# Expert stages: gates spread over the partitions by DMA through DRAM, and GpSimd multiplying by them in the last stage

### What does this kernel compute?

```python
# first expert layer (stage moe0): hidden size 256, one shared expert beside the 8
rw = softmax(x @ Wr); topw, topi = top_k(rw, 2); topw = topw / sum(topw)
mask = sum(one_hot(topi, 8) * topw[..., None])
h = gelu(einsum('bsd,edf->bsef', x, W1p) + b1p)
priv = einsum('bsef,efd->bsed', h, W2p) + b2p
out = gelu(x @ W1s + b1s) @ W2s + b2s + einsum('bsed,bse->bsd', priv, mask)
# last expert layer (stage moe1): hidden size 170, no shared expert
for e in range(8):
    hh = silu(flat @ w1[e].T) * (flat @ w3[e].T)
    out = out + weights[:, e:e + 1] * (hh @ w2[e].T)
```

### What was edited?

The gate matrices of 0s and 1s, the three bf16 parts of the gates and of the moe0 down bias, and TensorE's gate products are gone. The turn now transposes fp32 gates and its result goes to a DRAM scratch by DMA; for each unit with a gate, the SP queue reads one row of 4 KB from there into all 128 partitions of one of 5 buffers (4 in moe0), with two transfers where a tile holds two experts. The turn comes 3 units ahead of the first unit of its block in moe1, 1 unit in the count of moe0. In moe1 GpSimd multiplies by the gates, beside its residual; in moe0 VectorE still does, from SBUF instead of PSUM. The bias product of moe0 is in fp32.

```diff
-        nb, k = divmod(b - 2 - shared, per_block)
-        if k == 0 and 0 <= nb < blocks:
+        nb, k = divmod(b - 3 + early, per_block)
+        if k == 0 and 0 < nb < blocks:
             steps.append(("turn", nb, 0))
+        elif b == 2 + shared:
+            steps.append(("turn", 0, 0))
...
+def gate_pieces(k, size, gated):
+    if not gated:
+        return [(0, P, k)]
+    owner = [min((k * P + p) // size, NE - 1) for p in range(P)]
+    edges = [p for p in range(P) if p == 0 or owner[p] != owner[p - 1]] + [P]
+    return [(lo, hi, owner[lo]) for lo, hi in zip(edges, edges[1:])]
...
+    EARLY, GB = (3, 5) if gated else (1, 4)
...
-        gate_part = sb("gate_part", [P, 3, T, E], BF16)
-        gate_cols = sb("gate_cols", [P, T, C], BF16)
-        gate_t = sb("gate_t", [2 * C, N], BF16)
+        gate = sb("gate", [P, 2, SUB * B, C])
+        gate_t = sb("gate_t", [2 * C, 2, QB])
+        gate_wide = sb("gate_wide", [P, GB, B, QB])
...
+        def weigh(eng, n):
+            m = gates_to(n)
+            eng.wait_ge(hid_ready, TPU * (n + 1))
+            eng.wait_ge(wide_in[(m - 1) % GB], 16 * loads_to[m - 1])
+            tile = hid[:, n % HB, :, :, :]
+            eng.tensor_tensor(tile, tile, gate_wide[:, (m - 1) % GB, :, :].unsqueeze(1).broadcast_to([P, TPU, B, QB]),
+                              ALU.mult).then_inc(weighted, 1)
...
+                for nb in range(NB):
+                    sp.wait_ge(gate_in, nb + 1)
+                    for a in range(B):
+                        sp.dma_start(scratch[nb * NE:(nb + 1) * NE, a * QB:(a + 1) * QB],
+                                     gate_t[a * C:a * C + NE, nb % 2, :]).then_inc(gate_out, 16)
+                    sp.wait_ge(gate_out, 16 * B * (nb + 1))
+                    for k, ranges in enumerate(pieces):
+                        m = nb * len(pieces) + k
+                        if m >= GB:
+                            sp.wait_ge(weighted, m - GB + 1)
+                        for lo, hi, e in ranges:
+                            sp.dma_start(gate_wide[lo:hi, m % GB, :, :].rearrange("p b q -> p (b q)"),
+                                         scratch[nb * NE + e:nb * NE + e + 1, :].broadcast_to([hi - lo, B * QB])
+                                         ).then_inc(wide_in[m % GB], 16)
+                    if out is not None and nb:
+                        store(nb - 1)
...
-                            mm = pe.matmul(gate_ps[:, a, :], pick[half(a, GK), k - shared, :], gate_t[half(a, GK), cols],
-                                           start=True, stop=True)
-                        mm.then_inc(gate_mm, 1)
...
-                                pe.matmul(o_ps[half(a), :], b2_rows[half(a, GR), :], gate_t[half(a, GR), cols],
+                                pe.matmul(o_ps[half(a), :], b2[half(a, E), :], gate_t[half(a, E), nb % 2, :],
...
+                if gated:
+                    summed = None
+                    for step, n, i in steps:
+                        if step == "gate":
+                            weigh(pool, n)
+                            if summed is not None:
+                                add_residual(summed)
+                                summed = None
+                        elif step == "fin":
+                            summed = n
+                    add_residual(summed)
...
-                        tile = hid[:, n % HB, :, :, :]
-                        dve.tensor_tensor(tile, tile, gate_ps[:, :, :].unsqueeze(1).broadcast_to([P, TPU, B, QB]),
-                                          ALU.mult).then_inc(weighted, 1)
+                        if not gated:
+                            weigh(dve, n)
```

More of the change, by code:

```diff
@@ L1225, in _, with moe_steps @@
                         dve.reciprocal(rec[:, :, :], heads[:, :, :, C]).then_inc(rec_ready, 1)
-GATE_PARTS, BIAS_PARTS = (0, 0, 0, 1, 1, 2), (0, 1, 2, 0, 1, 0)
 LATE_LOGITS = 2
-def moe_steps(per_block, shared):
+def moe_steps(per_block, shared, early):
     blocks = N // QB
@@ L1272, in __init__ @@
         wr, w1, w2 = sb("router", [2 * C, NE]), sb("w1", [2 * C, per, 2, P]), sb("w2", [P, HT, C])
-        pick, rank = sb("pick", [2 * C, per - shared, P], BF16), sb("rank", [P, NE])
+        rank = sb("rank", [P, NE])
         b1 = None if gated else sb("b1", [P, HT])
-        b2 = None if gated else sb("b2", [NE + shared, 2, C])
-        self.tensors = wr, w1, w2, pick, rank, b1, b2
+        b2 = None if gated else sb("b2", [2 * C, C])
+        self.tensors = wr, w1, w2, rank, b1, b2
         self.router_in, self.w_in = sem("router_in"), sem("w_in")
@@ L1281, in __init__ @@
         self.router += [(rank[:, :], t["rank"].broadcast_to([P, NE]))]
-        self.rest = [] if gated else [(b1[:, :], source("b1")), (b2[:, 0, :], source("b2"))]
-        self.rest += [(w1[half(a), :, :, :], source("w1")) for a in range(2)]
-        self.rest += [(pick[half(a), :, :], source("pick")) for a in range(2)] + [(w2[:, :, :], source("w2"))]
+        self.rest = [] if gated else [(b1[:, :], source("b1"))]
+        self.rest += [] if gated else [(b2[a * C:a * C + NE + shared, :], source("b2")) for a in range(2)]
+        self.rest += [(w1[half(a), :, :, :], source("w1")) for a in range(2)] + [(w2[:, :, :], source("w2"))]
         self.loads = len(self.rest)
@@ L1292, in load, with moe_stage @@
             sp.dma_start(dst, src).then_inc(self.w_in, 16)
-def moe_stage(nc, name, H, XT, ident, identb, weights, size, shared, gated, denom_eps, residual=None, out=None):
+def moe_stage(nc, name, t, H, XT, ident, weights, size, shared, gated, denom_eps, residual=None, out=None):
     E = NE + shared
@@ L1302, in moe_stage @@
     HB = 8 if gated else 6
[L1303 to L1306, removed]
+    EARLY, GB = (3, 5) if gated else (1, 4)
+    steps = moe_steps(PER, shared, EARLY)
+    pieces = [gate_pieces(k, size, gated) for k in range(PER - shared)]
+    loads_to = [0] * (NB * (PER - shared))
+    for m in range(NB * (PER - shared)):
+        loads_to[m] = (loads_to[m - GB] if m >= GB else 0) + len(pieces[m % (PER - shared)])
+    scratch = t[name + "gates"]
     gates_to = lambda n: n // PER * (PER - shared) + max(n % PER - shared + 1, 0)
@@ L1311, in moe_stage @@
         sem = stage_semaphores(nc, ctx, name)
[L1312 to L1315, removed]
-        gate_part = sb("gate_part", [P, 3, T, E], BF16)
-        gate_cols = sb("gate_cols", [P, T, C], BF16)
-        gate_t = sb("gate_t", [2 * C, N], BF16)
+        wr, w1, w2, rank, b1, b2 = weights.tensors
+        gate = sb("gate", [P, 2, SUB * B, C])
+        gate_t = sb("gate_t", [2 * C, 2, QB])
+        gate_wide = sb("gate_wide", [P, GB, B, QB])
         logits = sb("logits", [P, T, NE])
@@ L1325, in moe_stage @@
         up = [ps(f"up{i}", [P, B, QB]) for i in range(2)]
-        gate_ps = ps("gate_ps", [P, B, QB])
+        logits_ps = ps("logits_ps", [P, B, QB])
         o_ps = ps("o_ps", [P, QB])
@@ L1332, in moe_stage @@
         first_centred, rest_centred = sem("first_centred"), sem("rest_centred")
-        exp_ready, cols_zero, first_cols = sem("exp_ready"), sem("cols_zero"), sem("first_cols")
+        exp_ready, cols_zero = sem("exp_ready"), sem("cols_zero")
         cols_ready, turned, gate_in = sem("cols_ready"), sem("turned"), sem("gate_in")
-        b2_step, b2_in = sem("b2_step"), sem("b2_in")
+        gate_out, wide_in = sem("gate_out"), [sem(f"wide_in{i}") for i in range(GB)]
         up_mm, act_done, hid_ready = sem("up_mm"), sem("act_done"), sem("hid_ready")
-        gate_mm, weighted, down_mm = sem("gate_mm"), sem("weighted"), sem("down_mm")
+        weighted, down_mm = sem("weighted"), sem("down_mm")
         o_copied, fin_mm, fin_read, mixed = sem("o_copied"), sem("fin_mm"), sem("fin_read"), sem("mixed")
@@ L1341, in moe_stage @@
         fin = fin_ps[:, :].rearrange("p (s b c) -> p s b c", s=SUB, b=B)
-        turned_ps = fin_ps[:, :].bitcast(BF16)
         by_tile = lambda x: x.rearrange("p (b t) c -> p t b c", b=B)
-        first_ps, later_ps = (gate_ps[:, 0, :], gate_ps[:, 1, :]), (o_ps, fin_ps)
+        first_ps, later_ps = (logits_ps[:, 0, :], logits_ps[:, 1, :]), (o_ps, fin_ps)
         late = [SUB + i * (NT - SUB) // LATE_LOGITS for i in range(LATE_LOGITS + 1)]
@@ L1374, in gating @@
                 ranks = rank[:, :].unsqueeze(1).broadcast_to([P, SUB * B, NE])
-                whole, rest, part = gate[:, rows, :], gate_rest[:, rows, :], [gate_part[:, i, rows, :] for i in range(3)]
+                whole = gate[:, nb % 2, :, 0:NE]
                 def first_max(src, largest):
@@ L1412, in gating @@
                 yield
[L1413 to L1416, removed]
+                eng.wait_ge(cols_zero, 1 + shared)
+                if nb >= 2:
+                    eng.wait_ge(turned, nb - 1)
+                eng.tensor_tensor(whole, p, oh, ALU.mult).then_inc(cols_ready, 1)
                 yield
[L1418 to L1428, removed]
+        def weigh(eng, n):
[5 more added lines that the diff above has]
```

(73 more changed lines are left out.)

### Where does the old version spend its time?

One profiled execution on the slowest core, in us unless ns is written; L12 is line 12 of the kernel. 1 busy time (PEld: TensorE's weight loads), 2 busy tenths in 40 slices (PEclk: granted clock), 3 DMA queues, 4 the chain that ended last, 5 costly groups with the idle time before them and its releaser, 6 DMA issues. The chain is left out here.

```text
span 2753.2 us, 36691 instructions
## 1 busy us (share of the span) xinstructions
PE 2494.4 (91%) x14204; PEld 985.1 (36%) x14204; DVE 1735.8 (63%) x3011; ACT 1286.6 (47%) x1505; POOL 911.1 (33%) x746
## 2 busy tenths in 40 slices
PE   7489999999999599997868899999999998689998
PEld 3233333333333343332645433333333332243332
DVE  6655454544444346666656688998888881068886
ACT  1323333333434355553335676666666666533332
POOL 5247777777777400000248820000000000200000
PEclk9689999999999789999877999999999999969999
DMA  2000000000000100000000000000000000010000
GB/s 68 18 1 1 1 1 1 1 1 1 1 1 1 30 1 1 1 0 11 1 10 1 1 1 1 1 1 1 1 1 1 1 1 1 1 32 9 8 5 12
DMA packets 12083, 16.10 MB, mean 6 GB/s; under 512 B 5414, under 2 KB 9451, under 8 KB 11603
## 3 DMA queue, kind: packets, MB, share of 16 engines
q1 hardware_dynamic: 11910, 13.76, 1.8%
HBM read 11.35 MB, written 2.20 MB: 5 GB/s over the span
## 5 line engine op out<-in xcount | busy, mean ns | idle before, releaser
L1207 DVE TENSOR_REDUCE at_mx<-at_max_ps 128x1 f32<-128x512 f32 (+3 forms) x1152 | 669.4, 638 | 141.1 <-PE at_max_ps L1059 88.8
L1136 ACT ACTIVATE at_probs<-at_exp_ps 128x1024 f32<-128x1024 f32 (+3 forms) x576 | 523.9, 951 | 266.2 <-PE at_exp_ps L1081 205.7
L664 POOL TENSOR_TENSOR at_total<-at_total,at_probs 128x1024 f32<-128x1024 f32 x224 | 528.7, 2360 | 123.9 <-ACT at_probs L616 106.4
L711 DVE CUSTOM_DVE_ANT_0 at_with_bias<-at_max_ps,at_spread 128x1024 bf16<-128x1024 f32 x256 | 313.2, 1223 | 332.5 <-PE at_max_ps L533 332.5
L616 ACT ACTIVATE at_probs<-at_exp_ps 128x1024 f32<-128x1024 f32 x256 | 262.4, 1025 | 395.4 <-PE at_exp_ps L562 388.5
L1059 PE MATMUL at_max_ps<-at_KT,at_QT 96*128 96x512 bf16 (+3 forms) x1152 | 368.8, 369 | 4.5 <-DVE at_mx L1207 3.8
L1081 PE MATMUL at_exp_ps<-at_QT,at_KT 99*128 99x512 bf16 (+3 forms) x1152 | 332.8, 366 | 7.7 <-ACT at_probs L1136 5.0
L1471 PE MATMUL moe_up<-XT,moe_w 64*128 64x512 f32 x1280 | 334.8, 639 | 0.5 <-ACT moe_hidden L1552 0.4
L1614 DVE TENSOR_TENSOR moe_hidden<-moe_hidden,moe_gate_ps 128x1024 f32<-128x1024 f32 (+1 forms) x152 | 253.2, 1666 | 114.6 <-ACT moe_hidden L1552 103.2
L1096 PE MATMUL at_o_ps<-at_probs,at_V 128*32 128x512 f32 (+3 forms) x2304 | 288.6, 573 | 11.8 <-ACT at_probs L1136 11.6
L1179 POOL TENSOR_TENSOR at_heads<-at_heads,at_rec 128x1024 f32<-128x1024 f32 x16 | 30.4, 1902 | 742.3 <-DVE at_rec L1225 742.2
(11 more groups left out here) (290 smaller groups left out, 2732.1 us busy)
## 6 DMA issues: line engine op xcount, KB each, us to landing
inv_rows<-x_rows_dram SPq DMA_DIRECT2D x8, 264.0 KB, 7.5
inv_chan<-x_chan_dram SPq DMA_DIRECT2D x4, 512.0 KB, 6.7
out_dram<-U SPq DMA_DIRECT2D x16, 128.0 KB, 1.8
moe_w<-moe_w_dram SPq DMA_DIRECT2D x3, 576.0 KB
moe_w<-moe_w_dram SPq DMA_DIRECT2D x2, 704.0 KB
at_QT<-at_nm_turned SPq DMA_DIRECT2D x48, 4.0 KB, 1.7
at_k_exp_rows<-at_k_exp_rows_dram SPq DMA_DIRECT2D x1, 396.0 KB
at_q_rows<-at_bias_part SPq DMA_DIRECT2D x12, 32.0 KB
```

What stands on the lines that cost most here:

```text
L664: pool.tensor_tensor(block_sum, block_sum, probs[:, n % PROBS, :, :], ALU.add).then_inc(total_step, 1)
L711: dve.tensor_tensor_reduce(with_bias[:, :], max_ps[:, :, :].rearrange("p a q -> p (a q)"), spread[:, start:start + 1024], 1.0, LOWEST, ALU ...
L1136: act.activation(probs[:, units % PROBS, :, c0:QB], exp_ps[slot % 2][:, :, c0:QB], ACT.Exp, scale=HD ** -0.5).then_inc(slot_done, 1)
L1207: dve.tensor_reduce(mx[:, n % 2, h * SUB + s, c:c + 1], max_ps[maxes % MAX_BUFS][:, 0:keys], AX.X, ALU.max).then_inc(max_read, 1)
```

### How fast was the old version?

| what | before |
|---|---|
| median of 3 runs (lowest to highest) | 2751.48 us (2746.02 to 2754.95) |
| profiled execution, its own time | 2754.88 us |
| its span | 2753.2 us |
| busy: TensorE, VectorE, ScalarE, GpSimd | 2494.4, 1735.8, 1286.6, 911.1 us |
| moe0: first and last Gelu start | 968.4 and 1280.6 us |
| moe1: first and last VectorE product of the up tiles start | 2436.7 and 2735.6 us |
| granted TensorE clock from 2450 us to 2550 us | 0.98 |

### What happened to the run time?

Change in run time: +2.8%.

| | before | after |
|---|---|---|
| median (lowest to highest) | 2748.75 us (2744.51 to 2754.95, 4 runs) | 2824.58 us (2820.81 to 2833.02, 4 runs) |
| ratio, 95% interval | | 1.0278 (1.0246 to 1.0311) |
| moe0: its first weight load to the first load of the next stage | 934.07 to 1297.82, 363.8 us | 935.48 to 1279.14, 343.7 us |
| moe1: its first weight load to the end of the span | 2407.18 to 2753.2, 346.0 us | 2381.05 to 2824.8, 443.8 us |
| one block of moe0, from one gate copy to the next | 1104.37 to 1142.81, 38.4 us | 1093.19 to 1130.13, 36.9 us |

The kernel is 76 us slower. The two stages went opposite ways: moe0 lost 20.1 us and moe1 gained 97.7 us. (The stretch between them, whose instructions are the same, took 1109.4 us before and 1101.9 us after; in the profiles of this study it lies between 1100.6 and 1109.4 us, so these 7 us are not the change's.)

What follows compares the result with a forecast made beforehand. The prediction took TensorE to bound both expert stages. Savings of 20, 20 and 8 us less costs of 14 and 8 made about 26 us less: 2724 us, range 2698 to 2752.

Steps and rivals of the forecast that it cites:

- the transfers would keep up with 512 KB in 2.9 us: Gate transfers: 512 KB each unit in 2.9 us needs about 180 GB/s; transfers of that size ran among 258 to 389 GB/s.
- GpSimd stays off the path: moe1: GpSimd's fp32 multiplication of 128x1024 takes 2.36 us, under 2.9 us, with some three units before the down product.
- the gate products hold TensorE for 0.31 us a unit: moe1's gate pair takes 0.31 of 3.14 us; removing it from 88 moe1 and 64 moe0 units saves 27 and 20 us.
- the loop through VectorE: moe1: the next second up product needs VectorE's multiplication, holding a unit near 2.9 us, so moe1 gives about 20 us.
- 8 us more in moe1: moe1: VectorE no longer multiplies by gates and its gate arithmetic stops delaying its other multiplication; perhaps 8 us more saved.
- fp32 turns and bias pairs: Turns, and bias pairs in moe0, become fp32: each costs at most some 0.6 us more, about 14 us in all 24.
- the trip through DRAM costs 3 to 5 us: Each stage's start: a DRAM trip costs 3 to 5 us, twice; 4 or 5 buffers cover it at each block's start.
- the terms of the sum: Both stages: 20 + 20 + 8 - 14 - 8, about 26 us less.
- The way to a slower kernel that was named: moe1: one DRAM row read 128 times at some 140 GB/s; 0.6 us more in 88 units, about 2790 us; slower: chance 0.15.

### Why was the prediction wrong?

The main cause of the measured outcome: in moe1 the wide gates (rows of gates, each read from DRAM into the partitions that it multiplies) are read in ranges of rows that follow the experts' bounds, and some of these ranges are carried by two of the 16 DMA engines. For stretches of every block the transfers ran at 49 to 53 GB/s with a busy share of 0.12 to 0.13, where moe0, whose transfers have 128 rows, had slices at up to 281 GB/s. For ranges of 82 and 46 rows this was shown alone: with the tiles of moe0 read as 82 and 46 rows the kernel took 3218.34 us, and as 80 and 48 rows 2829.96 us. That ranges of 86 and 38 rows do the same was not shown apart; the four come to 252 rows of 4 KB in a block, by estimate 20 us at 52 GB/s. One transfer of wide gates took 16.49 us to land (that it stood behind others in the same engines is likely, but not shown), TensorE's down products waited 96.0 us for GpSimd, whose gates were late, and a block of moe1 went from 36.9 to 48.4 us. With the ranges cut so that the larger part has a multiple of 16 rows, and nothing else changed, the kernel fell from 2824.58 to 2750.52 us. The gates' trip through DRAM made it dearer: with that trip alone left out of moe1 and the ranges kept, the kernel took 2779.22 us.

Point by point:

- That the transfers would keep up with 512 KB in 2.9 us, as transfers of 512 KB had run among 258 to 389 GB/s: this is the step that failed. The rate was read from transfers of 128 rows and put on ranges of other sizes. It held for moe0, whose tiles are whole. Cutting the ranges gave 74 us back.
- That GpSimd stays off the path, as its multiplication takes 2.36 us and has three units of slack: its own time was right (2.352 us, and with the ranges cut TensorE's down products waited only 3.0 us for it in moe1), but the conclusion failed on another engine. While GpSimd multiplies, VectorE's gate operations with two SBUF inputs wait for it to end (with the ranges cut, most took 0.6 to 2.1 us in the mean instead of 0.22), the product of the up tiles stands behind them, and TensorE's up products waited 24.9 us for that. With the ranges cut, this separated 2750.52 us from 2708.67 us, which the kernel took when inputs of those operations lay in PSUM. In the changed kernel as timed, where GpSimd was mostly waiting for gates, three of those operations still took 0.4 to 2.0 us in the mean, but TensorE's up products waited only 7.8 us for VectorE.
- That the gate products hold TensorE for 0.31 us a unit and that the loop through VectorE lets only some of it through, to about 2.9 us a unit: the size came out, the reason did not. With the slow ranges cut and the inputs of the gate operations in PSUM a unit took 2.93 us instead of 3.14, and a block 34.6 us instead of 36.9, but TensorE then waited only 2.9 us for VectorE at its up products in the whole stage: the 2.93 us are its own up and down products, 1.92 and 1.01 us. Before, the up products took 1.82 us to the start of the gate pair, so taking the pair out was worth 0.21 us a unit and not 0.31; that the loop was to take about as much off was luck.
- That VectorE, freed of the gate products, would give 8 us more in moe1, as its gate arithmetic would delay it no longer: TensorE had waited 2.0 us for VectorE at the gate products and 4.8 us at the turns, and with inputs in PSUM these waits were gone. With the ranges cut alone, the gate arithmetic delayed VectorE's product more than before.
- That fp32 turns and bias pairs cost at most 0.6 us more each, 14 us in all: the sum was too much, though a bias pair passed its bound. From their starts, a turn took 0.58 us instead of 0.33 and a bias pair 1.01 instead of 0.33, so about 16 x 0.25 + 8 x 0.68 = 9.4 us.
- That the trip through DRAM costs 3 to 5 us at the start of each stage and the buffers cover it at each block's: not seen as a cost in moe0, which took 50.6 us instead of 53.8 from its first weight load to its first gate copy, and which gave 20.1 us in all where the terms of the sum left it some 6 (20, less 16 times 0.6, less 4). A block of it gave 1.5 us, and its end, from the last Gelu's start to the last copy of the outputs, took 8.5 us instead of 13.2, as products and multiplications by the gates no longer take turns there; neither the end nor the start was in the sum rightly. In moe1 the buffers did not cover the trip, but the slack behind them did: with the ranges cut and inputs in PSUM GpSimd still waited 65.5 us for gates, and TensorE's down products 3.6 us for GpSimd.
- The way to a slower kernel that was named, one DRAM row read 128 times running at 140 GB/s, gave the right direction with a wrong reason: no run shows that rate for such reads, and moe0 reads its rows so, with slices at up to 281 GB/s. Its sum is loose too: 0.6 us in 88 units are 53 us, which makes 2804 us and not 2790 unless moe0's gain is taken off.

### What carries over to other kernels?

Read a transfer's rate from transfers of the same number of rows, not only of the same bytes: 82 and 46 rows ran at 52 GB/s where 80 and 48 did not hold up TensorE at all, and a busy share of 0.12 to 0.13 while transfers are in flight is the sign of two engines of 16. Where a tile must be loaded in odd ranges, cut off a part with a multiple of 16 rows; 30 such transfers a block cost less than 18 odd ones. Before work goes to GpSimd, look for operations of VectorE with two SBUF inputs at the same time, and for what stands behind them: placing one input in PSUM made the same move worth 1.5% instead of nothing.

### What did the runs show of the hardware?

- A slow transfer is paid for again on TensorE. In moe1 after the change, TensorE was idle from 2532 to 2538 us; its granted clock fell from 0.96 (2532 to 2534 us) to 0.50 of full speed, the lower of its two levels (1.2 GHz), and stayed there until 2544 us although it worked again from 2538. In the stage as a whole the output transposes took 433 ns in the mean instead of 288, which fits the lower clock; how much of the 97.7 us is the clock's was not measured apart.
- Where VectorE waits for GpSimd, it waits for the end of the multiplication: beside GpSimd's multiplications VectorE's product with one input in PSUM kept 1221 ns and its 128x64 reductions 0.21 to 0.22 us, while two operations with two SBUF inputs, read one by one with the ranges cut, ended within 0.1 us of GpSimd's. One input in SBUF is not always safe: with the gate inputs in PSUM, the addition of a constant to the 128x8 columns, whose only tile is in SBUF, took 1013 ns in the mean beside 166 where GpSimd doesn't multiply; why it waits was not tested. GpSimd's own multiplication lost nothing: 2352 ns with them, 2357 ns without.
- A store that shares the queue suffers too: 128 KB of output landed in 6.1 us in the median in moe1 after the change, 1.8 us before.
